# Moving the first tile of a feed-forward stage into the last two steps of the attention stage before it

**Profiler page.** One profiled execution on the slowest core, in us unless ns is written; L12 is line 12 of the kernel. 1 busy time (PEld: TensorE's weight loads), 2 busy tenths in 40 slices (PEclk: granted clock), 3 DMA queues, 4 the chain that ended last, 5 costly groups with the idle time before them and its releaser, 6 DMA issues. The chain is left out here.

```text
span 943.8 us, 19483 instructions
## 1 busy us (share of the span) xinstructions
PE 881.8 (93%) x6022; PEld 814.8 (86%) x6022; DVE 739.0 (78%) x1668; ACT 562.6 (60%) x1921; POOL 422.9 (45%) x353
## 2 busy tenths in 40 slices
PE   7889999999999979977899999999967999999996
PEld 5789899999999968866799999999956888888896
DVE  3678787778677752587888888888858999999996
ACT  3587788788788855521456555655544555455442
POOL 4243353434223346311555555555634545545542
PEclk9999999999999999998999999999979999999999
DMA  9400100100000003100000000000000000000001
GB/s 295 136 1 2 28 1 2 28 1 2 23 1 2 1 21 123 12 3 1 1 0 0 0 0 0 0 0 1 1 4 1 18 17 17 17 22 17 17 24 34
DMA packets 28425, 20.56 MB, mean 22 GB/s; under 512 B 15005, under 2 KB 27214, under 8 KB 28238
## 3 DMA queue, kind: packets, MB, share of 16 engines
q1 hardware_dynamic: 28366, 19.83, 7.1%
HBM read 15.24 MB, written 4.19 MB: 21 GB/s over the span
## 5 line engine op out<-in xcount | busy, mean ns | idle before, releaser
L607 ACT ACTIVATE sx<-sx,mn 128x77 f32<-128x77 f32 x512 | 176.4, 354 | 14.7 <-DVE mn L724 14.7
L418 POOL TENSOR_TENSOR sx<-sx,rs 128x1232 f32<-128x1232 f32 x32 | 72.1, 2253 | 114.8 <-DVE rs L731 114.8
L607 ACT ACTIVATION_READ_ACCUMULATOR sx<-sx,mn 128x1 f32 x512 | 99.5, 194 | 0.0
L1656 ACT ACTIVATE c_sx<-c_sx,factor 128x1232 f32<-128x1232 f32 x32 | 42.5, 1327 | 91.9 <-POOL c_sx L1459 91.9
L1377 POOL TENSOR_TENSOR q_out<-q_grid,q_scale 128x960 f32<-128x960 f32 (+2 forms) x37 | 59.5, 1609 | 82.1 <-DVE q_grid L1364 82.1
L126 PE MATMUL d_ps_g<-wff_high,xqT_high 128*128 128x512 f32 (+1 forms) x192 | 76.5, 399 | 9.9 <-DVE xqT_low L1891 9.7
L534 PE MATMUL a_ps_y<-VO_high,pT_high 128*128 128x256 f32 x320 | 82.7, 297 | 0.3 <-ACT pT_high L597 0.2
L1330 POOL TENSOR_TENSOR q_v<-q_in,q_inv 128x960 f32<-128x960 f32 (+2 forms) x37 | 59.5, 1607 | 43.2 <-DVE q_inv L1323 43.2
L1459 POOL TENSOR_TENSOR c_sx<-c_sx,c_mn 128x1232 f32<-128x1232 f32 x32 | 72.1, 2252 | 13.9 <-DVE c_mn L1749 13.9
L534 PE MATMUL a_ps_y<-VO_low,pT_high 128*128 128x256 f32 x320 | 78.3, 283 | 0.0
L1565 PE MATMUL c_ps_o<-VB,work 128*128 (+4 forms) x640 | 74.7, 273 | 0.7 <-DVE c_onT_low L1731 0.7
(11 more groups left out here) (235 smaller groups left out, 2701.5 us busy)
## 6 DMA issues: line engine op xcount, KB each, us to landing
X<-in_x SPq DMA_DIRECT2D x4, 1024.0 KB, 9.2
out<-X SPq DMA_DIRECT2D x32, 128.0 KB, 1.7
wnat<-in_ffn SPq DMA_DIRECT2D x1, 2112.0 KB, 10.3
mask<-in_mask_a SPq DMA_DIRECT2D x4, 308.0 KB, 5.7
mask<-in_mask_c SPq DMA_DIRECT2D x4, 308.0 KB, 6.8
X<-in_L_WkT SPq DMA_DIRECT2D x2, 512.0 KB, 5.5
X<-in_L_WvT SPq DMA_DIRECT2D x2, 512.0 KB, 9.7
work<-in_L_Wq SPq DMA_DIRECT2D x1, 1024.0 KB, 9.5
```

What stands on the lines that cost most here:

```text
L418: nc.gpsimd.tensor_tensor(by_head(sx[:, t % 2, :]), by_head(sx[:, t % 2, :]), rs[:].unsqueeze(2).to_broadcast([P, H, NK]), ALU.mult).then_ ...
L607: op = nc.scalar.activation(s, s, ACT.Exp, bias=mn[:, k:k + 1], scale=-1.0, accum_out=sm[:, k:k + 1])
```

**Starting point.**

| what | before |
|---|---|
| median of 3 runs | 948.0 us (947.61 to 949.62) |
| the profiled execution, its own time | 945.79 us |
| its span in the trace | 943.8 us |
| TensorE busy | 881.8 us (93%) |
| VectorE busy | 739.0 us (78%) |
| ScalarE busy | 562.6 us (60%) |
| GpSimd busy | 422.9 us (45%) |
| chain that ended last, by engine | PE 20%; DVE 3%; issue 2%; POOL 1% |

**Reference program.**

```python
def fp4_quant_dequant(x):              # blocks of 16 along the last dimension
    scale = max(max(abs(xb)) / 6.0, 1e-12)
    idx = searchsorted(_MID, abs(xb / scale))
    return _GRID[idx] * sign(xb) * scale

def _L1_ffn_ref(x, w_gate, w_up, w_down):          # widths 256 -> 704 -> 256
    h = silu(fp4_linear(x, w_gate)) * fp4_linear(x, w_up)
    return fp4_linear(h, w_down)

x = x + _L0_xattn_ref(_layernorm(x), ...)
x = x + _L0_ffn_ref(_layernorm(x), ...)
x = x + _L1_xattn_ref(_layernorm(x), ...)          # the second attention
x = x + _L1_ffn_ref(_layernorm(x), w_gate, w_up, w_down)   # the last stage
```

**Patch.** The turned rows, their high and low part, the gate and up products and the silu of the last stage's tile 0 now run in the second attention: the turning in PE's step T, the rest in step T + 1. For this, six functions are moved in front of both stages, and `xqT`, the three banks `ps_g` and the bank `ps_x` are placed once and used by both stages (as `qT`, `ps_s` and `ps_x` of the attention). The last stage skips these operations for tile 0; its multiplication for tile 0 stays where it was.

```diff
+        xqT = [place(held_c, "xqT_" + n, [P, DC, P], FP32R) for n in ("high", "low")]
+        ps_g, ps_x = bank(held_c, "ps_g", -(-2 * F // BANK)), bank(held_c, "ps_x")
...
+        def gate_up(pe, t):
+
+            pe.wait_ge(xT_low, t + 1)
+            if later(t):
+                pe.wait_ge(h_done, t)
...
                             if valid(t - 2):
                                 out_product(t - 2)
+                            if is_tile(t, T):
+                                turned_x(pe, 0, 0)
                             if is_tile(t, T + 1):
+                                pe.wait_ge(masked, NG * T)
+                                gate_up(pe, 0)
                                 turn_weights(UNITS)
...
                             if valid(t - 2):
                                 out_transposes(t - 2)
+                            if is_tile(t, T + 1):
+                                high_x(act, 0)
...
                             if is_tile(t, T + 1):
                                 enlarged(act, -3, 1)
                                 layernorm(act, 3, 1)
+                                act.wait_ge(o_done, T)
+                                silu(act, 0)
                                 high_weights(UNITS)
...
                             if valid(t - 2):
                                 low_out(t - 2)
+                            if is_tile(t, T + 1):
+                                low_x(dve, 0)
...
-                        if valid(i + 1):
-                            low_x(i + 1)
+                        if valid(i + 1) and not is_tile(i, -1):
+                            low_x(dve, i + 1)
...
-                        if valid(i):
-                            gate_up(i)
-                        if valid(i + 1):
-                            transposes(i + 1, 1 - u)
+                        if valid(i) and not is_tile(i, 0):
+                            gate_up(pe, i)
+                        if valid(i + 1) and not is_tile(i, -1):
+                            turned_x(pe, i + 1, 1 - u)
...
-                        if valid(i):
-                            gate_up(i)
-                        if valid(i + 1):
-                            front(i + 1)
+                        if valid(i) and not is_tile(i, 0):
+                            silu(act, i)
+                        if valid(i + 1) and not is_tile(i, -1):
+                            high_x(act, i + 1)
```

More of the change, by code:

```diff
@@ L1260, in build @@
         rstd_done = folds["d"][2]
+        xqT = [place(held_c, "xqT_" + n, [P, DC, P], FP32R) for n in ("high", "low")]
+        ps_g, ps_x = bank(held_c, "ps_g", -(-2 * F // BANK)), bank(held_c, "ps_x")
+        gate, upper = ps_g[:, 0:F], ps_g[:, F:2 * F]
+        sg = work[:, 0:F]
         twice_done, near_done, gate_done = sem("d_twice_done"), sem("q_near_done"), sem("d_gate_done")
@@ L1384, in repeated, with turned_x, high_x, low_x @@
             nc.scalar.activation(qout[u][:, 0:HALF], qout[u][:, HALF:P], ACT.Copy).then_inc(twice_done, 1)
+        def turned_x(pe, t, u):
+            pe.wait_ge(q_done, count(t - AHEAD))
+            if later(t):
+                pe.wait_ge(xT_low, t)
+            for c in range(DC):
+                mm = nc.tensor.transpose(ps_x[:, c * P:(c + 1) * P], qout[u][:, (FC + c) * P:(FC + c + 1) * P], ident[:])
+            mm.then_inc(xT_done, 1)
+        def high_x(act, t):
+            act.wait_ge(xT_done, t + 1)
+            if later(t):
+                act.wait_ge(gu_done, t)
+            nc.scalar.activation(xqT[0][:], ps_x[:, 0:D].rearrange("p (c n) -> p c n", c=DC), ACT.Copy).then_inc(xT_out, 1)
+        def low_x(dve, t):
+            dve.wait_ge(xT_out, t + 1)
+            if later(t):
+                dve.wait_ge(gu_done, t)
+            nc.vector.tensor_tensor(xqT[1][:], ps_x[:, 0:D].rearrange("p (c n) -> p c n", c=DC), xqT[0][:],
+                                    ALU.subtract).then_inc(xT_low, 1)
+        def gate_up(pe, t):
+            pe.wait_ge(xT_low, t + 1)
+            if later(t):
+                pe.wait_ge(h_done, t)
+            for a in (BANK, 0, 2 * BANK):
+                z = min(a + BANK, 2 * F)
+                for c in range(DC):
+                    mm = split_product(nc, ps_g[:, a:z].rearrange("p (r n) -> p r n", n=P), [x[:, c, :] for x in xqT],
+                                       [w[:, a // P:z // P, c * P:(c + 1) * P] for w in wff], c == 0, c == DC - 1)
+                if a == 0:
+                    mm.then_inc(gate_done, 1)
+            mm.then_inc(gu_done, 1)
+        def silu(act, t):
+            act.wait_ge(gate_done, t + 1)
+            if later(t):
+                act.wait_ge(h_done, t)
+            nc.scalar.activation(sg, gate, ACT.Silu).then_inc(silu_done, 1)
         def attention_c():
@@ L1389, in attention_c @@
                 pT, xnT = (work[:, a:a + n * P].rearrange("p (c n) -> p c n", n=P) for a, n in ((0, KC), (KC * P, DC)))
-                qT, onT = ([place(tmp, f"c_{m}T_" + n, [P, DC, P], FP32R) for n in ("high", "low")] for m in ("q", "on"))
+                qT, onT = xqT, [place(tmp, "c_onT_" + n, [P, DC, P], FP32R) for n in ("high", "low")]
                 mn, rs = (place(tmp, "c_" + n, [P, H]) for n in ("mn", "rs"))
                 on = work[:, (KC + DC) * P:(KC + DC) * P + D]
-                ps_s = bank(tmp, "c_ps_s", 3)
+                ps_s = ps_g
                 ps_p = [bank(tmp, f"c_ps_p{n}") for n in range(2)]
-                ps_x = bank(tmp, "c_ps_x")
                 ps_o = bank(tmp, "c_ps_o")
@@ L1859, in build @@
         with ExitStack() as tmp:
-            xqT = [place(tmp, "xqT_" + n, [P, DC, P], FP32R) for n in ("high", "low")]
             hqT = [[place(tmp, f"hqT{u}_" + n, [P, FC, P], FP32R) for n in ("high", "low")] for u in range(2)]
-            sg = work[:, 0:F]
-            ps_g = bank(tmp, "d_ps_g", -(-2 * F // BANK))
-            ps_x = bank(tmp, "d_ps_x")
             ps_h = bank(tmp, "d_ps_h", 2)
@@ L1867, in build @@
             ps_b = bank(tmp, "d_ps_b")
-            gate, upper = ps_g[:, 0:F], ps_g[:, F:2 * F]
             FIRST, LO, HI, LAST = -1, BEHIND + 1, T - BEHIND - 1, T + BEHIND
@@ L1886, in _ @@
                 def _(dve):
[L1887 to L1892, removed]
                     def low_h(t, u):
@@ L1948, in _ @@
                 def _(pe):
[L1949 to L1968, removed]
                     def hidden(t, u):
@@ L2010, in _ @@
                 def _(act):
[L2011 to L2022, removed]
                     def hidden(t, u):
```

**Outcome.** The kernel now needs 0.51% more time.

| what | before | after |
|---|---|---|
| median | 948.34 us (20 executions) | 953.67 us (20 executions) |
| ratio of the times | 1 | 1.0051, 95% interval 1.0036 to 1.0066 |
| the profiled execution, its own time | 945.79 us | 953.07 us |
| its span in the trace | 943.8 us | 951.0 us |

The change makes the kernel slower by 0.51%, that is 948.34 x 0.0051 = 4.8 us; the two medians lie 5.3 us apart. One execution of the changed kernel took 1769.58 us; it is left out of the ratio.

A forecast was written before the change was run, and what follows sets the result against it. The prediction took a chain of dependences at the seam as the bound: 3.6 us later tile 1 plus a likely 2.6 us of half clock, by weight 5.5 us, gave 953.5 us, 8 times in 10 between 949.8 and 956.0 us.

The forecast's parts named there:

- the products are not removed but moved onto the wait between the stages: Seam: tile 0's products, 6.7 us, go ahead of the last weight turning; before, they overlapped 7.1 us of VectorE's work.
- no engine is saturated at the seam: Seam between attention and last stage: no engine is saturated; the chain is a sequence of dependences.
- The sum: Whole kernel: later low part of tile 1 plus likely half clock in its products, 3.6 to 6.2 us, by weight 5.5 us.
- the stage begins about 6.3 us later: Last stage's start: 6.7 us products plus 0.3 us split less some 0.7 us for TensorE working longer, at 703.6 us.
- the 2.5 us from the last weight turning to the block's end: Attention's end: after the last weight turning the attention needs 2.5 us to the block's end.
- tile 1's products start 3.6 us later: Last stage: low part of tile 1 ready at 711.6 us instead of 707.97 us, 3.6 us later.
- the clock falls to half in the idle stretch and lengthens tile 1's products by 2.6 us: TensorE nearly idle some 9 us ahead of tile 1; its products then take 6.7 us instead of 4.1 us, held likely.
- nothing behind tile 1 takes the delay back: Last stage behind tile 1: order unchanged, no slack seen that takes the 3.6 us back.
- The other way: Seam: TensorE's clock never falls, products take 4.1 us, stage starts near 700.6 us, tile 1 0.7 us late; time 948.7 us.

**Why the prediction was right, and what it mis-sized.**

The main cause: before, the gate and up products of tile 0 ran beside some 7 us of rounding work on VectorE that tile 1 needs; the change puts them ahead of the end of the attention's block, which every engine has to wait for, so VectorE idles 6.93 us there and the rounding runs alone afterwards. Tile 1's products start 2.9 to 3.3 us later for it, and TensorE, nearly idle meanwhile, starts them at half clock, which costs 1.8 us more. With the rounding moved along, the same change took 946.92 us instead of 953.67 us, although the stage began no earlier: that shows the lost overlap to be the cause. That the executions of the change merely met a lower clock does not explain it: at mean granted clocks of 0.977 and 0.978 the kernel before took 946.93 to 948.53 us, the change 951.47 to 953.74 us.

- That the products are not removed but moved onto the wait between the stages: right. With the products and the silu back in the last stage and the rest left moved, the kernel took 946.75 us, 0.18% under before.
- That no engine is saturated at the seam: not so while tile 0's products ran, when TensorE was busy 4.99 of 5.00 us, at half clock. The sum did not use it.
- That the stage begins about 6.3 us later: close. Counted from the attention's last out product (its product with the output weights, which every kernel has), against a kernel in which only the buffers are shared (947.94 us, as before), it begins 5.7 us later. Three terms in this were off and partly cancelled. I gave the products 6.7 us less 0.7 us for a clock that rises earlier; they took 5.2 us (697.25 to about 702.5 us). I gave 0.3 us to the split squeezed into ScalarE's order; from the start of the out product before the last to that of the last one the changed kernel took 0.07 us longer (3.78 us against 3.71 us). And I took the 2.5 us from the last weight turning to the block's end as unchanged; it is 2.9 us, because the silu, held up by its table load of 1.28 us, stands ahead of the last weights' copies on ScalarE: these start 1.1 us after the start of the weight turning (702.46 and 703.59 us) instead of 0.7 us (697.58 and 698.25 us).
- That tile 1's products start 3.6 us later: 3.3 us against the kernel in which only the buffers are shared, 2.9 us against the trace before.
- That the clock falls to half in the idle stretch and lengthens tile 1's products by 2.6 us: the mechanism was right, the term was mis-sized. The products took 5.9 us, not 6.7 us, against 4.1 us at full clock: 1.8 us. I had taken over the length of tile 0's products in the trace before, where the clock rose later: there it stood at 0.50 for the 5 us from 700 us on, in which the products began; here it was 0.83 on the mean from 716 to 720 us, 2.6 us after tile 1's first product.
- That nothing behind tile 1 takes the delay back: right. In the traces of before (first row) and after (second row), the low part of tile 2 is 7.15 us apart, and the end of the span 7.2 us (943.8 and 951.0 us).

```profile
712.96 0.41 DVE L1891 TENSOR_TENSOR xqT_low<-d_ps_x,xqT_high 128x256 fp32r<-128x256 f32 x1
720.11 0.41 DVE L1411 TENSOR_TENSOR xqT_low<-ps_x,xqT_high 128x256 fp32r<-128x256 f32 x1
```

- The sum, 3.6 to 6.2 us and by weight 5.5 us, met a measured 5.3 us between the medians (948.34 and 953.67 us) and 4.8 us by the ratio. That the forecast of 953.5 us comes so near is partly luck: the 1.9 us by which 5.5 us exceeds 3.6 us are a term of 2.6 us taken as likely only, and meet a term of 1.8 us that was there in the traced execution; and the errors in the stage's begin partly cancelled.
- The other way, that the clock never falls at the seam and the kernel is only 0.7 us slower, is not the usual case. One trace shows it, of the change with extra matmuls in TensorE's idle time: the clock stayed at 1.00 through the seam, tile 1's products started 0.9 us later after the out product than in the trace before (15.5 us against 14.7 us), and the span ended 0.9 us later after it. Of the change itself the fastest execution took 947.84 us with a mean granted clock of 0.986, while the profiled one had 0.977; no trace shows whether the clock stayed up at the seam in it.

The clock's share by the timings: with 38 extra matmuls in TensorE's idle time the kernel took 950.24 us, 0.25% over before (0.03% to 0.46%) instead of 0.51% (0.36% to 0.66%). That would split the loss in about equal halves between order and clock, but the intervals overlap, and in the three of its ten executions with a mean granted clock of 0.977 it took 952.91 to 953.94 us, as the change does. The traces give the clock 1.8 of 4.7 to 5.2 us; the share over many executions stays open.

**What to carry to other kernels.**

Work moved ahead of a point where all engines meet is hidden only if it ends before what already ends last there; if it ends later, everything behind the meeting point is moved by it, and whatever ran beside it before now runs alone. Before moving work across such a point, list what the other engines do beside it today: moving the small split alone gained 0.18%, and moving the long products with it lost 0.51%. Here the stretch that left TensorE nearly idle was paid twice in the traced execution, once in the later start of tile 1's products (2.9 to 3.3 us) and once at half clock in them (1.8 us).

**What the runs showed of the hardware.**

- The clock at the seam does not fall at the same time in each execution. It was 1.00 from 684 to 692 us in the trace before, and 0.50 from 684 us on in the changed kernel, although the order of work is the same up to there and TensorE was busy 3.60 of the 4 us from 680 to 684 us. In the trace of the kernel with extra matmuls it stayed at 1.00 from 680 to 716 us. The last 20 matmuls of 34 columns ahead of the seam (line 1613) took 4.32 us at half clock in the changed kernel, against 2.32 us for the same ones in the trace before (line 1565): this alone is 2.0 of the 7.2 us by which the two spans differ. It is no part of the change's price: the kernel in which only the buffers are shared, as fast as before, also has 4.32 us there. Over the 19 executions of the change that the ratio takes in, a lower mean clock goes with a longer time, from 947.84 us at 0.986 to 957.44 us at 0.971.

Windows of the kernel before (stretch, length, busy time of PE, PEld, DVE, ACT and POOL with instruction counts, granted clock, DMA share, GB/s):

```profile
684.00:688.00 4.00, 2.28 (x18) 1.64 (x17) 2.44 (x8) 3.17 (x5) 1.92 (x3) 1.00 0.00 0
688.00:692.00 4.00, 3.28 (x28) 2.89 (x27) 3.00 (x10) 1.23 (x4) 1.24 (x2) 1.00 0.02 4
```

- The load of ScalarE's table for the silu took 1.28 us in both kernels. Before, it ran at 700.80 us, ahead of the wait for the products, and cost nothing; in the changed kernel it began at 701.64 us, after 5.10 us of waiting for them, and delayed the copies of the last weights. The Trainium skill, ScalarE: Activation LUTs, section Table sets: the hidden batching unit, says that the compiler's back end puts a load before every activation that needs one; the trace agrees, with one load just ahead of the silu in either kernel. In the changed kernel the silu's own wait for its products stood ahead of the load.
